# The last two octets' second layer in one stage, and the inverses spread as bfloat16 pieces

### Which function is being tuned?

```python
q = broadcast(query[:, None, :])
din = concatenate([q, keys, q - keys, q * keys], axis=-1)     # 256 wide
h = relu(din @ W1 + b1)                                       # 80
h = relu(h @ W2 + b2)                                         # 40
logits = h @ W3 + b3                                          # 1
scores = where(arange(T) < seq_len[:, None], logits, -2**32 + 1)
out = softmax(scores) @ keys
return concatenate([out, query], axis=-1)
```

### Which lines change?

Layer 2 of octet 31 is written to the two banks of the heads and to the banks of tails and scores. Its heads follow the inverses, and come ahead of the layer-2 tails of octet 30. The inverses are cut by VectorE into bfloat16 pieces and spread by sixteen bfloat16 products into the free part of two layer-2 banks. The exponentials of groups 13 and 14 are both turned before the last layer 3 and copied by one ScalarE instruction. The scores of the last group, and the pooled sums of the late groups, change banks to suit.

```diff
+        def layer2_bank(g, p):
+            if g < LAST:
+                return bank_of(p)
+            return (head_ps, side_ps)[p % 2][:, p // 2]
+
+        def scores_of(k):
+            return pair_ps[:, 0] if k == GROUPS - 1 else out_ps
+
+        SPREAD = 2 * MOST * (GROUPS - LATE)
+
+        def inverses_of(r, c, o):
+            at = T + (GROUPS - LATE) * (MOST * c + o)
+            return pair_ps[:, 2 + r, at:at + GROUPS - LATE]
...
-                if g == LAST:
-                    pe.wait_ge(late_act, 1)
-                    pe.wait_ge(late_dve, 1)
-                elif shared_by(g) == 0:
+                if shared_by(g) == 0:
                     wait(pe, h2_ready, 3 * g - 1)
                 for col in range(2):
                     if col == 1 and g < LAST:
                         wait(pe, h2_ready, 3 * g)
+                    if col == 1 and g == LAST:
+                        pe.wait_ge(tail_ready, LAST + 1)
+                        pe.wait_ge(soft_step, 2 * (GROUPS - 1))
...
-            def inverses_out(r):
-                if r == 0:
-                    pe.wait_ge(share_ready, 2)
-                    pe.wait_ge(inv_ready, 1)
-                else:
-                    pe.wait_ge(inv_done, 1)
+            def inverses_out():
+                pe.wait_ge(share_ready, 2)
+                pe.wait_ge(inv_cut, 2)
                 for o in range(MOST):
-                    for p in (2 * r, 2 * r + 1):
-                        quad = slice(QUAD * p, QUAD * (p + 1))
-                        last = nc.tensor.matmul(
-                            inverses_of(p, o), share[quad, o].rearrange("j s e -> j (s e)"),
-                            inv_total[quad, 0:GROUPS - LATE], start=True, stop=True, skip_group_check=True)
+                    for c in range(2):
+                        for r in range(2):
+                            half = slice(HALF * r, HALF * (r + 1))
+                            for s in range(SIDES):
+                                last = nc.tensor.matmul(
+                                    inverses_of(r, c, o)[HALF * s:HALF * (s + 1)], half_share[half, o, c, s],
+                                    inv_pieces[half], start=False, stop=True, skip_group_check=True)
                 last.then_inc(inv_done, 1)
...
+            layer1_heads(LAST)
+            layer3(LAST - 2)
+            pe.wait_ge(tail_ready, LAST)
+            layer1_tails(LAST)
+            layer2_heads(LAST - 1)
+            inverses_out()
             layer2_heads(LAST)
-            inverses_out(0)
+            layer2_tails(LAST - 1)
             layer2_tails(LAST)
-            inverses_out(1)
             layer3(LAST - 1)
             turn_exponentials(GROUPS - 3)
+            turn_exponentials(GROUPS - 2)
             layer3(LAST)
-            turn_exponentials(GROUPS - 2)
+            pe.wait_ge(turn_ready, 1)
             pe.wait_ge(rows_in[0], 16)
-            pe.wait_ge(turn_ready, 1)
...
-            layer2_half(LAST - 1)
             tails_out(LAST)
             exponentials(GROUPS - 2)
+            layer2_half(LAST - 1)
             layer2_half(LAST)
-            turned_out(0)
-            turned_out(1)
+            turned_out()
             last_exponentials(GROUPS - 1)
...
+            def cut_inverses():
+                dve.wait_ge(inv_ready, 1)
+                of = inv_total[:, 0:GROUPS - LATE]
+                nc.vector.scalar_tensor_tensor(inv_rest[:], high(of), less_high, of, ALU.mult, ALU.add
+                                               ).then_inc(inv_cut, 1)
+                dve.wait_ge(inv_cut, 1)
+                nc.vector.scalar_tensor_tensor(inv_pieces[:], inv_rest[:], last_piece, high(inv_rest[:]),
+                                               ALU.mult, ALU.subtract).then_inc(inv_cut, 1)
...
+                if step == LAST:
+                    cut_inverses()
                 heads(step)
...
+            masked_scores(GROUPS - 2)
             layer2_half(LAST - 1)
-            masked_scores(GROUPS - 2)
             layer2_half(LAST)
             divide(0)
             divide(1)
-            for k in range(GROUPS - LATE, GROUPS - 1):
-                inverses(k, k + 1)
             masked_scores(GROUPS - 1)
+            inverses(GROUPS - LATE, GROUPS - 1)
```

More of the change, by code:

```diff
@@ L50 @@
 PICK_AT = IOTA_AT + T
-PIECE_AT = PICK_AT + MOST * SIDES
+PIECE_AT = PICK_AT + MOST * 2 * SIDES
 TURN_AT = PIECE_AT + MOST * SIDES + 2
@@ L94, in build @@
         pieces = sbuf("pieces", [128, T], BF16)
-        share = sbuf("share", [128, MOST, SIDES, E])
+        inv_rest = sbuf("inv_rest", [128, GROUPS - LATE])
+        inv_pieces = sbuf("inv_pieces", [128, GROUPS - LATE], BF16)
+        half_share = sbuf("half_share", [128, MOST, 2, SIDES, E], BF16)
         share_pieces = sbuf("share_pieces", [128, MOST, SIDES, E], BF16)
@@ L111, in build @@
         iota = c[:, IOTA_AT:PICK_AT]
-        ident = c[:, PICK_AT:PIECE_AT].rearrange("p (o s) -> p o s", o=MOST)
+        half_signs = c[:, PICK_AT:PIECE_AT].rearrange("p (o c s) -> p o c s", o=MOST, c=2)
         signs = c[:, PIECE_AT:TURN_AT - 2].rearrange("p (o s) -> p o s", o=MOST)
@@ L117, in build @@
         head_ps = psum("head_ps", [128, SIDES, 512])
-        tail_ps = psum("tail_ps", [128, 512])
+        side_ps = psum("side_ps", [128, 2, 512])
         pair_ps = psum("pair_ps", [128, PAIRS, 512])
-        out_ps = psum("out_ps", [128, 512])
+        tail_ps, out_ps = side_ps[:, 0], side_ps[:, 1]
         first_in, second_in, third_in, rest_in, lengths_in = (
@@ L145, in build @@
         inv_ready = sem("inv_ready")
+        inv_cut = sem("inv_cut")
         inv_done = sem("inv_done")
@@ L195, in shared @@
             return bank_of(p)[:, SHARED_AT:SHARED_AT + T]
-        def inverses_of(p, o):
-            at = GROUPS * (MOST * (p // 2) + o)
-            return head_ps[:, p % 2, at:at + GROUPS - LATE]
+        def layer2_bank(g, p):
[8 more added lines that the diff above has]
+            return pair_ps[:, 2 + r, at:at + GROUPS - LATE]
         def high(x):
@@ L208, in late, with turn_columns @@
             return k - (GROUPS - LATE)
-        def turn_bank(n):
-            return (tail_ps, pair_ps[:, 3], tail_ps)[n]
+        PLACES = T // PART * PAIRS * MOST * SIDES
+        def turn_columns(n):
+            return tail_ps[:, 0:PLACES] if n == LATE - 1 else pair_ps[:, 1, PLACES * n:PLACES * (n + 1)]
         def late_columns(o):
@@ L219, in late_bank @@
         def late_bank(n, o=0):
-            return pair_ps[:, n + o]
+            return pair_ps[:, 2 + o] if n == LATE - 1 else head_ps[:, n]
         block = ctx.enter_context(nc.Block())
@@ L285, in shares @@
                                       ).then_inc(share_ready, 1)
-                nc.gpsimd.tensor_copy(share[:], ident[:, :, :, None].broadcast_to([128, MOST, SIDES, E])
+                nc.gpsimd.tensor_copy(half_share[:], half_signs[:, :, :, :, None].broadcast_to([128, MOST, 2, SIDES, E])
                                       ).then_inc(share_ready, 1)
@@ L379, in layer2_heads @@
                             nc.tensor.matmul(
-                                bank_of(2 * r + col)[HALF * s:HALF * (s + 1), 0:T], w2_head[half],
+                                layer2_bank(g, 2 * r + col)[HALF * s:HALF * (s + 1), 0:T], w2_head[half],
                                 h1[half, g % H1_SLOTS, s, col], start=True, stop=True, skip_group_check=True)
@@ L386, in layer2_tails @@
                     rows = slice(QUAD * p, QUAD * (p + 1))
-                    last = nc.tensor.matmul(bank_of(p)[:, 0:T], w2_tail[rows], tails[rows, g % TAIL_SLOTS],
+                    last = nc.tensor.matmul(layer2_bank(g, p)[:, 0:T], w2_tail[rows], tails[rows, g % TAIL_SLOTS],
                                             start=False, stop=True, skip_group_check=True)
@@ L395, in layer3 @@
                     pe.wait_ge(late_dve, g - LAST + 2)
+                if g == LAST - 2:
+                    pe.wait_ge(h2_ready, 3 * (LAST - 1))
                 if g == 0:
@@ L401, in layer3 @@
                     last = nc.tensor.matmul(
-                        out_ps[QUAD * p:QUAD * (p + 1), 0:T], w3[:, o], h2[:, g % H2_SLOTS, p],
+                        scores_of(k)[QUAD * p:QUAD * (p + 1), 0:T], w3[:, o], h2[:, g % H2_SLOTS, p],
                         start=o == 0, stop=o == MOST - 1)
@@ L435, in turn_exponentials @@
                 pe.wait_ge(exp_ready, k + 1)
-                if n == 2:
-                    pe.wait_ge(turn_ready, 1)
                 for part in range(T // PART):
@@ L441, in turn_exponentials @@
                         last = nc.tensor.matmul(
-                            turn_bank(n)[at:at + m, PAIRS * MOST * SIDES * part:PAIRS * MOST * SIDES * (part + 1)],
+                            turn_columns(n)[at:at + m, PAIRS * MOST * SIDES * part:PAIRS * MOST * SIDES * (part + 1)],
                             expo_late[:, n, PART * part + at:PART * part + at + m], turn, start=True, stop=True)
```

(54 more changed lines are left out.)

### What did one profiled run look like?

How to read it: one execution, slowest core, us unless ns; L and a number is a source line. 1 busy time by engine, 2 the same in 40 slices (tenths; PEclk the granted TensorE clock), 3 DMA queues, 4 the chain that set the end, 5 groups by cost and what they waited for, 6 DMA issues and landing times.

```text
span 110.5 us, 5187 instructions; the slowest of 8 cores (109.4 to 110.5 us)
## 1 busy us (share of the span) xinstructions
PE 104.7 (95%) x2046; PEld 66.5 (60%) x2046; DVE 83.3 (75%) x368; ACT 83.3 (75%) x229; POOL 71.7 (65%) x84
## 2 busy tenths in 40 slices
PE   4969997999999999999999999999999999999991
PEld 2336664666556666666666666666666665665860
DVE  1453225778998888998888898888888988877451
ACT  5036875979697979899797979797979889695451
POOL 0029999989896959595959778695959598000000
PEclk9999999999999999999999999999999999999999
DMA  3899997556444344445455444444443566640023
GB/s 83 205 277 260 310 322 226 149 148 159 120 125 139 122 125 141 140 147 150 155 148 154 151 153 137 115 126 117 142 141 133 142 196 208 205 177 10 0 71 97
DMA packets 6546, 16.93 MB, mean 153 GB/s; under 512 B 974, under 2 KB 2126, under 8 KB 6222
## 3 DMA queue, kind: packets, MB, share of 16 engines
q1 hardware_dynamic: 6522, 16.60, 50.8%
HBM read 16.09 MB, written 0.51 MB: 150 GB/s over the span
## 4 chain that ended last, share of the span: by engine, by line
PE 87%; DMA 6%; DVE 3%; issue 1%; SPq 1%
PE head_ps L345 23%; PE pair_ps L379 20%; PE pair_ps L387 15%; PE out_ps L401 13%; PE tail_ps L353 9%; DMA keys<-keys_t 6%; PE pair_ps L449 3%; PE pair_ps L414 2%; DVE product L654 1%; DVE pieces L637 1%; PE head_ps L428 1%; DVE rest_of L630 1%; SPq L231 0%; SPq L227 0%; PE tail_ps L441 0%
## 5 line engine op out<-in xcount | busy, mean ns | idle before, releaser
L654 DVE CUSTOM_DVE_ANT_0 product<-pair_ps,keys 128x200 f32<-128x200 f32 x104 | 31.8, 363 | 7.4 <-PE pair_ps L414 7.4
L269 POOL TENSOR_TENSOR w_scaled<-w,q 128x384 f32<-128x384 f32 x30 | 24.9, 830 | 19.1 <-DVE pieces L637 11.7
L274 POOL TENSOR_TENSOR w_own<-w_scaled,w_key 128x384 f32<-128x384 f32 x30 | 30.5, 1016 | 2.4
L520 ACT ACTIVATE h<-pair_ps,q 128x200 f32<-128x200 f32 x60 | 22.4, 424 | 11.6 <-PE pair_ps L387 11.6
L345 PE MATMUL head_ps<-keys,w_own 64*64 64x200 f32 x496 | 28.5, 342 | 1.6 <-DMA keys<-keys_t 0.9
L379 PE MATMUL pair_ps<-h,w 64*64 64x200 f32 x512 | 27.9, 330 | 0.1
L608 DVE TENSOR_SCALAR h<-head_ps,head_bias 128x200 f32<-128x200 f32 x62 | 23.4, 419 | 5.7 <-PE head_ps L345 5.6
L503 ACT ACTIVATE h<-head_ps,head_bias 128x200 f32<-128x200 f32 x62 | 23.2, 425 | 3.6 <-PE head_ps L345 1.6
L345 PEld LDWEIGHTS head_ps<-keys,w_own 64*64 64x64 f32 x496 | 16.0, 132 | 12.9 <-issue 10.1
L379 PEld LDWEIGHTS pair_ps<-h,w 64*64 64x64 f32 x512 | 19.5, 132 | 3.0 <-issue 0.7
L387 PE MATMUL pair_ps<-tails,w 32*128 32x200 f32 x256 | 20.0, 380 | 0.0
(11 more groups left out here) (57 smaller groups left out, 66.1 us busy)
## 6 DMA issues: line engine op xcount, KB each, us to landing
keys<-keys_t SPq DMA_DIRECT2D x32, 400.0 KB, 3.7
rows<-key_rows SPq DMA_DIRECT2D x3, 800.0 KB
late_out<-pooled_late SPq DMA_DIRECT2D x2, 128.0 KB, 2.0
w<-first SPq DMA_DIRECT2D x1, 148.0 KB, 2.4
c<-rest SPq DMA_DIRECT2D x1, 145.0 KB, 6.9
late_out<-pooled_late SPq DMA_DIRECT2D x2, 64.0 KB, 1.6
q<-second SPq DMA_DIRECT2D x1, 113.5 KB, 4.6
w<-third SPq DMA_DIRECT2D x1, 96.0 KB, 5.8
```

The source lines that it names most:

```text
L269: nc.gpsimd.tensor_tensor(w_scaled[:], w1_prod[:, None, :].broadcast_to(shape), q_all[:, g, :, None].broadcast_to(shape), ALU.mult).then_i ...
L274: nc.gpsimd.tensor_tensor(w_own[:, g % OWN_SLOTS], w_scaled[:], w_key[:, None, :].broadcast_to(shape), ALU.add).then_inc(own_step, 1)
L520: nc.scalar.activation(h2[:, g % H2_SLOTS, p], bank_of(p)[:, 0:T], ACT.Relu, bias=b2_col).then_inc(h2_ready, 1)
L654: last = nc.vector.tensor_tensor_reduce(out=product[:, g % 2, p], in0=shared(p), in1=keys[:, g, p], scale=1.0, scalar=0.0, op0=ALU.mult, o ...
```

### How long did it take before?

| | before |
|---|---|
| median of 3 runs | 115.02 us |
| the three runs | 112.1, 126.98, 115.02 us |
| time of the profiled execution | 112.38 us |
| its span on the core shown | 110.5 us (other cores 109.4 to 110.4) |
| TensorE (PE) busy | 104.7 us, 95% |
| VectorE (DVE) busy | 83.3 us, 75% |
| ScalarE (ACT) busy | 83.3 us, 75% |
| GpSimd (POOL) busy | 71.7 us, 65% |
| share of the chain that ended last | PE 87%, DMA 6%, DVE 3% |
| granted TensorE clock | full in all 40 slices |

### What did the forecast say?

TensorE was taken to bound the end. About 0.4 us freed plus a 0.10 us pause removed, half lost to a ReLU wait, moved 112.1 to 111.9 us; predicted 112.0 us, range 111.3 to 114.6 us.

### Did it help?

Change in run time: -0.71%.

| | before | after |
|---|---|---|
| median of 20 runs each | 113.24 us | 111.94 us |
| lowest and highest | 111.89, 126.98 us | 111.25, 114.2 us |
| ratio after to before | | 0.9929, 95% interval 0.9902 to 0.9956 |
| profiled execution | 112.38 us | 113.89 us |
| from the start of octet 31's layer-1 heads to the last scaling, core 0 | 9.60 us | 9.22 us |

The change made the kernel faster by 0.7%, which is 0.8 us of 113 us (0.0071 x 113), with an interval from 0.5 to 1.1 us. The ratio leaves out the slower runs of both kernels, so it shows less than the two medians do, and the profiled execution of after is one of those: TensorE of its core 6 stood still for 1.70 us at 17.53 us, and its granted clock was 0.50 from 20 to 23 us.

The account below looks back on a forecast made before the run.

Parts of the forecast that it names:

- The forecast change: Whole kernel: the end moves from 112.1 to 111.9 us, 0.2%; within 2% had chance 0.94.
- the size of the sum: Up to octet 31's layer 3: 102.6 + 0.1 + 1.26 + 0.15 = 104.1 us, where it started at 104.28 us.
- That the time would be 112.0 us: Whole kernel: predicted 112.0 us, range 111.3 to 114.6 us, since repeated times of before scatter upward.
- That the float32 products cost the 0.8 us that they hold the chain: Before octet 31's scores: removing eight float32 products that hold the chain 0.44, 0.10 and 0.25 us, about 0.8 us.
- That the new products cost 0.3 to 0.45 us: Same place: sixteen 64 by 64 bfloat16 products cost 0.3 to 0.45 us, so the exchange frees about 0.4 us.
- That octet 30's layer 2 would end 4.06 us after octet 31's heads begin: Octet 30's layer 2, now behind octet 31's layer-2 heads, ends at about 102.6 us by the chain.
- a new wait, two ReLUs one after the other: Before octet 31's layer 3: ReLUs of about 0.63 us each allow 104.1 us; TensorE alone would allow 103.9 us.
- That nothing shortens behind the last scores: Behind octet 31's layer 3: softmax and equally long pooling keep their length, so the end moves by the same 0.2 us.
- That the joined order (octet 31's layer-2 heads ahead of octet 30's layer-2 tails) would take back part of what the products free: Last stage: the 0.10 us pause goes, but the new ReLU wait loses half of what TensorE gains.
- That the cuts on VectorE cost nothing: Two small cuts of the inverses fall into VectorE's idle time before octet 31's heads and cost nothing.

Follow-up runs that it names:

- A second comparison: The whole change run again, unaltered, against the kernel before on another chip: 113.84 us, ratio 0.9947 (0.9896 to 0.9998).
- three kernels of the old order: Kernel before unchanged (115.1 us), with the bfloat16 products alone (114.01 us), and without any product for the inverses (114.19 us).
- three of the joined one: The whole change (113.84 us), the changed kernel without products for the inverses (113.52 us), and with the float32 products (114.58 us).
- the moved loads: Key-row loads moved behind key loads of octets 16, 20, 24: kernel before 115.78 us, whole change 113.55 us, old order with bfloat16 products 115.47 us.

### Why the direction was right, the time was met by luck, and the gain was forecast too small

The main cause: spreading the inverses of the softmax sums by sixteen bfloat16 products in place of eight float32 ones, at a place where TensorE sets the end. With these products alone, in the old order, the last stretch of the kernel (from octet 31's first layer to the last scaling) fell from 9.60 to 9.30 us; with the whole change it fell to 9.22 us. With the spreading of the inverses left out, the old order takes 9.16 us, so there the float32 products cost 0.44 us and the bfloat16 ones 0.14 us.

- **That the kernel would be a little faster: right.** The forecast change was 0.2%, and the measured one is 0.7%, with an interval from 0.4% to 1.0%. The step that failed is the size of the sum: it counted 0.18 us up to the start of octet 31's layer 3, where the traces show 0.38 us (5.74 to 5.36 us after octet 31's heads).
- **That the time would be 112.0 us: met by luck.** The median of 20 runs is 111.94 us. The forecast counted from 112.1 us, the lowest of the three times of before, where the median of 20 was 113.24 us; the low start made up for the gain that was too small.
- **That the float32 products cost the 0.8 us that they hold the chain: mis-sized.** Left out of the old order they give back 0.44 us (9.60 to 9.16 us). The last 0.25 us of them ran beside octet 31's ReLU (103.50 to 104.13 us), and layer 3 of octet 31, at 104.28 us, had to wait for that in any case.
- **That the new products cost 0.3 to 0.45 us, estimated from four loads of 32 rows by 128 columns that took 0.11 us: mis-sized.** Their loads took 0.36 us in all, as estimated, but they ran under the matmuls of layer 2 ahead of them, and the chain carries only 0.12 us. With them left out of the changed kernel the stretch shrinks by 0.16 us (9.22 to 9.06 us). The estimate took load time for chain time. The two errors partly cancel: the forecast had about 0.4 us freed by the exchange, the old order shows 0.30 us.
- **That octet 30's layer 2 would end 4.06 us after octet 31's heads begin (102.6 - 98.54): it ended after 3.92 us** (101.57 - 97.65), in part for the same reason.
- **That a new wait, two ReLUs one after the other, would take back about half of TensorE's gain: wrong in size.** The wait is there: the chain stands for 0.76 us until the ReLU of octet 30 is done. But the second ReLU did not set octet 31's scores. The two began 0.55 us apart, the second was over at 102.76 us, and layer 3 of octet 31 began at 103.01 us, behind layer 3 of octet 30 and the turning of two groups. The forecast had it 5.56 us after octet 31's heads, and 5.36 us if TensorE alone set it (103.9 - 98.54); the trace has 5.36 us.
- **That nothing shortens behind the last scores: right.** From the start of octet 31's layer 3 to the last scaling both kernels took 3.86 us.
- **That the joined order (octet 31's layer-2 heads ahead of octet 30's layer-2 tails) would take back part of what the products free: wrong, it adds a little.** With the spreading of the inverses left out, the joined order took 9.06 us and the old one 9.16 us. With float32 products in two rounds the joined order took 10.47 us, longer than the 9.60 us of the kernel before. The joined order pays only with cheap products, and about 0.1 us then.
- **That the cuts on VectorE cost nothing: right.** In the trace of after they take 0.23 us each ahead of the ReLU of octet 31's heads, and that ReLU starts 0.91 us after the heads in both kernels (99.45 - 98.54 and 98.56 - 97.65).

In sum 0.38 us is shown as saved work, 0.30 us of it by the products. The comparison of 20 runs gives 0.5 to 1.1 us. A second comparison, on a chip where most cores paused, gave a ratio of 0.9947 (0.9896 to 0.9998), which holds 0.38 us, and the unchanged kernel against itself gave 0.9981 (0.9933 to 1.003). What lies beyond 0.38 us is not explained. One candidate is TensorE's pauses beside the loads of the key rows, which the last three groups are pooled from: 0.2 to 1.7 us on most cores of two chips. They lengthened the stretch by 1.07 to 1.28 us on the mean in three kernels of the old order and by 0.81 to 0.84 us in three of the joined one. That would fit, but it rests on one profile each, and the two profiles of the main comparison have no such pause. The other is the steps ahead of octet 31: its heads start at a median of 97.8 us on the eight cores of before and 97.5 us on the seven of after that were not held up, but from core to core they scatter by 1.1 us.

### What carries over to other kernels?

Price a small matmul by leaving it out, not by its load time and not by the chain alone. Sixteen bfloat16 products with 0.36 us of loads added 0.14 to 0.16 us, as the loads fitted under the matmuls ahead. Eight float32 products held the chain for 0.8 us in the old order and cost 0.44 us there; in the joined one they held it for 1.10 us and cost 1.41 us. The chain shows one path: where a second path ends as late, removing a piece gives back less, and it does not show what a piece slows beside it. Before regrouping a stage, look at what the group will wait for; here joining two octets exchanged a 0.10 us pause for a 0.76 us one and was worth about 0.1 us. When the slowest of eight cores is timed, read a saving of a third of a per cent from a stretch that repeats within 0.06 us on all cores without a pause, not from the total; and take both ends of it from the same view.

### What was not expected of the hardware?

**Thirteen columns cost as much as two hundred.** In the joined order with float32 products, eight float32 records with 128-column weights and 13 columns of data held the chain for 0.55 us, as long as eight with 200 columns did in layer 2's tails (0.55 us a step). Their loads took 181 to 187 ns each. The two halves of octet 31's layer-2 heads between them slowed as well, from 0.39 and 0.34 us to 0.50 us each, where the tile shape changes from 32 by 128 to 64 by 64 and back. The Trainium skill, TensorEngine Tiling (Array Packing), section Key Properties, says that changing the tiling mode drains TensorE. The slower halves agree; no run here separates a drain from the loads.

**TensorE can stand still in straight code, and goes on 1.3 to 1.8 us after a block of instructions has come.** In the last steps it stood still for up to 1.71 us, on core after core at the same place in its program (behind the 29th TensorE record of the step), in or just behind the steps in which the key rows (three loads of 800 KB) had been under way. Blocks of instructions move on a DMA queue of their own (queue 8, 16 blocks of about 0.02 MB). The last block ahead of a pause's end had finished moving 1.3 to 1.7 us before TensorE went on, in all 36 pauses of 0.19 to 1.71 us that stand on the chains from 94 us on. On core 0 of the whole change profiled again, the block moved from 98.92 to 100.24 us and a pause of 1.01 us ended at 101.79 us. The pauses elsewhere fit as well: those near 17.5 us, the one at 56.92 us beside the moved loads, and those near 70 us ended 1.3 to 1.8 us after a block. In the first profile of before, where no core paused in the last steps, the block had landed 3.6 to 4.5 us ahead of the 29th record (on core 0 it moved from 94.55 to 95.73 us).

Beside the row loads the blocks come later: in the kernel before, the block ahead of that one began to move at 89.0 to 92.5 us in two profiles with the row loads beside it, and at 86.1 to 87.4 us with the row loads moved away, on the seven cores that had not paused earlier. The chips of these runs differ, the profile does not say which engine a block is for, and no run held back a block by itself: the cause is inferred from the times. The Trainium skill, Runtime: NRT & Kernel Launch, section Instruction fetch mechanics, says that the sequencer refills its instruction memory over its own DMA queue in 16 KiB blocks, and that the cost of crossing a block is mostly hidden. The size of the blocks agrees with the 0.02 MB; that the cost is hidden does not hold for these pauses, with 0.2 to 1.7 us on most cores of two chips.
